# 128-row placements by 0/1 weights, and a first attention loop that goes one unit at a time

## The edit

The strip's weights are laid out four times, each with ones in its own 32 rows and zeros in the rest, so that each placement is a product over 128 rows. The three further copies are made on GpSimd from a row mask that comes with the constants. The loop steps by one unit, and each step has two score products, the two products of maxima of the unit 12 ahead, and the products by values of the unit two back. The other steps keep their place, now counted in units, and ScalarE copies a job's output always after the second Exp of the next job's second unit.

```diff
@@ def _(pool) @@
+            pool.wait_ge(ld_more, 16)
+            for g in range(1, G):
+                pool.tensor_scalar(place[:, g * 5 * P:(g + 1) * 5 * P], w0[:, W_PLACE:W_MORE],
+                                   w0[:, W_GROUP + g:W_GROUP + g + 1], None, ALU.mult).then_inc(place_rest, 1)
@@ def place_rows(n) @@
-                dst, at, rows = placed_bank(n), slice(a * QN, (a + 1) * QN), slice(g * STRIP, (g + 1) * STRIP)
+                dst, at, first = placed_bank(n), slice(a * QN, (a + 1) * QN), g * 5 * P
                 if b is None:
-                    mm = pe.matmul(dst, place[rows, 4 * P:5 * P], kk[rows, at], start=True, stop=True)
+                    mm = pe.matmul(dst, place[:, first + 4 * P:first + 5 * P], kk[:, at], start=True, stop=True)
                 else:
-                    pe.matmul(dst, place[rows, b * P:(b + 1) * P], q_hi[rows, at], start=True, stop=False)
-                    mm = pe.matmul(dst, place[rows, (2 + b) * P:(3 + b) * P], q_lo[rows, at], start=False, stop=True)
+                    hi, lo = first + b * P, first + (2 + b) * P
+                    pe.matmul(dst, place[:, hi:hi + P], q_hi[:, at], start=True, stop=False)
+                    mm = pe.matmul(dst, place[:, lo:lo + P], q_lo[:, at], start=False, stop=True)
@@ def place_group(g) @@
+                pe.wait_ge(place_rest, g)
@@ the loop @@
-            for n in range(-AHEAD, NU + 2, 2):
-                work, ahead = 0 <= n < NU, n + AHEAD < NU
-                if work:
+            for n in range(-AHEAD, NU + 2):
+                if 0 <= n < NU:
                     scores(n, 0)
                     scores(n, 1)
-                if ahead and n > -AHEAD:
+                if 2 - AHEAD <= n < NU - AHEAD:
                     maxima(n + AHEAD)
-                elif n >= 2 and not ahead:
+                if n >= 2:
                     outputs0(n - 2)
-                if work:
-                    scores(n + 1, 0)
-                if ahead and n > -AHEAD:
-                    maxima(n + 1 + AHEAD)
-                if work:
-                    scores(n + 1, 1)
-                if ahead and n >= 2:
-                    outputs0(n - 2)
-                if n >= 2:
-                    outputs0(n - 1)
-                j = (n + 4) // KB
-                if -AHEAD <= n < -AHEAD + 6:
+                j, k = (n + 3) // KB, n - (NU - AHEAD)
+                if n % 2 and n < 6 - AHEAD:
                     place_group((n + AHEAD) // 2 + 1)
...
-                if n >= -4 and n % KB == 4 and j < JOBS:
+                if n >= -3 and n % KB == 5 and j < JOBS:
                     max_T(j)
@@ ScalarE's loop @@
-                    if n > KB and (n % KB, a) == ((2, 0) if n - n % KB < NU - AHEAD - 2 else (1, 1)):
+                    if n > KB and (n % KB, a) == (1, 1):
                         heads_out(n // KB - 1)
@@ def _(dve) @@
-            dve.tensor_copy(place[:], w0[:, W_PLACE:W_MORE]).then_inc(place_set, 1)
+            dve.tensor_scalar(place[:, 0:5 * P], w0[:, W_PLACE:W_MORE], w0[:, W_GROUP:W_GROUP + 1], None,
+                              ALU.mult).then_inc(place_set, 1)
```

More of the change, by code:

```diff
@@ L54 @@
 W_MORE = W_PLACE + 5 * P
+W_GROUP = W_MORE + PAIRS + 1
+W_END = W_GROUP + G
 PLACED = 6 * G
@@ L124, in build @@
         early = ExitStack()
-        w0, place = sb("w0", [P, W_MORE + PAIRS + 1], F32, early), sb("place", [P, 5 * P], F32R, early)
+        w0, place = sb("w0", [P, W_END], F32, early), sb("place", [P, G * 5 * P], F32R, early)
         rows3, rows_r = sb("rows3", [3, S + P], F32, early), sb("rows_r", [3, S + P], F32R, early)
@@ L206, in build @@
         ld_x, ld_we = [sem(f"ld_x{n}") for n in range(NQ)], [sem(f"ld_we{n}") for n in range(4)]
-        const_set, place_set, rows_set, w1_scaled, wk_set = (
-            sem(n) for n in ("const_set", "place_set", "rows_set", "w1_scaled", "wk_set"))
+        const_set, place_set, place_rest, rows_set, w1_scaled, wk_set = (
+            sem(n) for n in ("const_set", "place_set", "place_rest", "rows_set", "w1_scaled", "wk_set"))
         dft_a, dft_a_sb, dft_m, dft_m_sb, dft_c, dft_c_sb = (
@@ L732, in _ @@
             pe.wait_ge(ld_more, 16)
-            for n in range(-AHEAD, NU + 2, 2):
-                work, ahead = 0 <= n < NU, n + AHEAD < NU
-                if work:
+            for n in range(-AHEAD, NU + 2):
+                if 0 <= n < NU:
                     scores(n, 0)
                     scores(n, 1)
-                if ahead and n > -AHEAD:
+                if 2 - AHEAD <= n < NU - AHEAD:
                     maxima(n + AHEAD)
-                elif n >= 2 and not ahead:
+                if n >= 2:
                     outputs0(n - 2)
-                if work:
-                    scores(n + 1, 0)
-                if ahead and n > -AHEAD:
-                    maxima(n + 1 + AHEAD)
-                if work:
-                    scores(n + 1, 1)
-                if ahead and n >= 2:
-                    outputs0(n - 2)
-                if n >= 2:
-                    outputs0(n - 1)
-                j = (n + 4) // KB
-                if -AHEAD <= n < -AHEAD + 6:
+                j, k = (n + 3) // KB, n - (NU - AHEAD)
+                if n % 2 and n < 6 - AHEAD:
                     place_group((n + AHEAD) // 2 + 1)
-                if n == -6:
+                if n == -5:
                     values0()
@@ L759, in _ @@
                     sim_norms()
-                if n == -4:
+                if n == -3:
                     pe.wait_ge(sim_root, 1)
@@ L776, in _ @@
                     place_rows(21)
-                if n == -2:
+                if n == -1:
                     pe.wait_ge(placed_act, placed(19))
@@ L781, in _ @@
                     place_rows(23)
-                k = n - (NU - AHEAD)
-                if k in (0, 2):
+                if k in (1, 3):
                     heads_T(k // 2, 0)
-                elif k == 4:
+                elif k == 5:
                     att_T(0)
-                elif k == 8:
+                elif k == 9:
                     project_T0(0)
-                elif k == 10:
+                elif k == 11:
                     u_products(0)
@@ L1530, in constants @@
     first = (slope.view(np.uint32) & np.uint32(0xFFFFF000)).view(np.float32)
-    more = np.zeros((P, 5 * P + PAIRS + 1), np.float32)
+    more = np.zeros((P, 5 * P + PAIRS + 1 + G), np.float32)
     for g in range(G):
@@ L1547, in constants @@
         more[g * STRIP + DH:g * STRIP + 2 * DH, 5 * P + PAIRS] = -1.0
+        more[g * STRIP:(g + 1) * STRIP, 5 * P + PAIRS + 1 + g] = 1.0
     rows01 = np.zeros((2, 2 * DH, QN), np.uint16)
```

## The program it belongs to

```python
x = _layernorm(x + _L0_attn_ref(x, Wq, Wk, Wv, Wo), axis=-1)   # 16 heads of 8, 4 key/value heads
q = (x @ Wq).reshape(b, s, H, HD).transpose(0, 2, 1, 3)
...
attn = jnp.einsum('bhqd,bhkd->bhqk', q, k) * scale
attn = attn + slopes[None, :, None, None] * rel[None, None, :, :]
attn = jax.nn.softmax(attn, axis=-1)
out = jnp.einsum('bhqk,bhkd->bhqd', attn, v)
```

## Baseline

| what | before |
| --- | --- |
| median of 3 runs | 385.51 us (384.99 to 388.18) |
| the profiled execution's own time | 388.89 us |
| its span on the slowest core, core 6 | 386.7 us |
| spans of the 8 cores | 377.4 us (core 4) to 386.7 us (core 6) |
| TensorE busy | 342.2 us, 88% |
| VectorE busy | 265.3 us, 69% |
| ScalarE busy | 204.5 us, 53% |
| mean granted clock of TensorE, core 4 and core 6 | 0.905 and 0.869 |

### One profiled run, no edit

How to read it: one execution, slowest core, us unless ns; L and a number is a source line. 1 busy time by engine, 2 the same in 40 slices (tenths; PEclk the granted TensorE clock), 3 DMA queues, 4 the chain that set the end, 5 groups by cost and what they waited for, 6 DMA issues and landing times.

```text
span 386.7 us, 7006 instructions; the slowest of 8 cores (377.4 to 386.7 us)
## 1 busy us (share of the span) xinstructions
PE 342.2 (88%) x2716; PEld 220.2 (57%) x2716; DVE 265.3 (69%) x439; ACT 204.5 (53%) x433; POOL 84.6 (22%) x139
## 2 busy tenths in 40 slices
PE   8899999999999999999999986536985799999692
PEld 5458454454445545454445443325764799999591
DVE  0654268889898988888896023467646678888756
ACT  3361567878787887878787841130542022333321
POOL 1003100444443333000000021350005114533103
PEclk9655559999999999999999996585798689999987
DMA  7391000000000000000000050087000000000000
GB/s 160 106 285 81 1 0 3 1 3 3 3 3 2 3 1 3 3 1 3 3 1 2 3 108 3 0 190 140 5 3 2 1 0 2 0 3 3 0 0 14
DMA packets 7863, 11.06 MB, mean 29 GB/s; under 512 B 1555, under 2 KB 6675, under 8 KB 7318
## 3 DMA queue, kind: packets, MB, share of 16 engines
q1 hardware_dynamic: 7296, 9.20, 9.9%
q0 software_dynamic: 384, 1.05, 1.2%
q10 hardware_dynamic: 150, 0.36, 0.3%
HBM read 7.14 MB, written 0.13 MB: 19 GB/s over the span
## 4 chain that ended last, share of the span: by engine, by line
PE 70%; ACT 11%; DVE 9%; DMA 5%; issue 3%; SPq 1%; POOL 1%; POOLq 0%; DVEq 0%; ACTq 0%
PE ps_lo L647 17%; PE ps_lo L635 16%; ACT probs L1112 8%; PE ps_hi L613 3%; PE ps_hi L935 3%; PE ps_hi L937 3%; PE ps_hi L936 3%; DMA w<-w_in 2%; PE ps_lo L548 2%; PE ps_lo L935 2%; PE ps_lo L549 2%; PE ps_lo L937 2%; PE ps_lo L936 2%; DMA k_rep<-qk_p 1%; PE ps_hi L824 1%
## 5 line engine op out<-in xcount | busy, mean ns | idle before, releaser
L1258 DVE TENSOR_REDUCE mx<-ps_hi 128x2 f32<-128x1024 f32 x128 | 151.0, 1221 | 39.4 <-PE ps_hi L613 37.9
L1112 ACT ACTIVATE probs<-ps_lo 128x512 f32<-128x512 f32 x256 | 134.1, 605 | 32.6 <-PE ps_lo L635 32.6
L635 PE MATMUL ps_lo<-q,k 64*128 64x512 f32 x256 | 89.7, 483 | 4.1 <-ACT q L1051 0.9
L647 PE MATMUL ps_lo<-probs,v_all 128*32 128x256 f32 x1024 | 70.6, 389 | 0.0
L635 PEld LDWEIGHTS ps_lo<-q,k 64*128 64x128 f32 x256 | 36.7, 188 | 57.7 <-ACT probs L1112 42.8
L613 PE MATMUL ps_hi<-k,q 64*128 64x512 f32 x256 | 59.6, 443 | 0.0
L647 PEld LDWEIGHTS ps_lo<-probs,v_all 128*32 128x32 f32 x1024 | 26.3, 109 | 27.9 <-ACT probs L1112 11.1
L613 PEld LDWEIGHTS ps_hi<-k,q 64*128 64x128 f32 x256 | 31.3, 202 | 6.0 <-issue 4.1
L1454 DVE SCALAR_TENSOR_TENSOR tok<-ps_hi,w_rt,tok 128x256 f32<-128x256 f32 (+1 forms) x64 | 29.0, 509 | 6.2 <-PE ps_hi L937 5.5
L444 POOL TENSOR_SCALAR mx_parts<-mx_whole 128x8 fp32r<-128x8 f32 x16 | 3.7, 233 | 130.3 <-DVE mx_whole L1265 65.9
L935 PE MATMUL ps_hi<-w_hi,op_hi 128*128 128x256 f32 (+1 forms) x84 | 25.7, 306 | 0.0
(11 more groups left out here) (274 smaller groups left out, 454.6 us busy)
## 6 DMA issues: line engine op xcount, KB each, us to landing
w_raw<-w_exp SPq DMA_DIRECT2D x4, 1024.0 KB, 12.0
q_rep<-qk_p SPq DMA_DIRECT2D x12, 128.0 KB, 5.1
k_rep<-qk_p POOLq DMA_DIRECT2D x8, 128.0 KB, 4.4
x0T<-x_t SPq DMA_DIRECT2D x2, 256.0 KB, 4.3
q<-mrow SPq DMA_DIRECT2D x32, 4.0 KB
q_rep<-seg_rows SPq DMA_DIRECT2D x2, 256.0 KB, 4.5
k_rep<-seg_rows SPq DMA_DIRECT2D x2, 256.0 KB, 5.0
k_rep<-qk_p SPq DMA_DIRECT2D x4, 128.0 KB, 5.3
```

What stands on the lines that cost most here:

```text
L635: pe.matmul(score0_bank(n, s), k0[rows, k_at:k_at + P], q0[rows, q_at:q_at + QN], start=True, stop=True, tile_position=(s * BAND, 0)).then ...
L647: mm = pe.matmul(o_bank()[32 * r:32 * r + 32, 0:OW], v_all[:, at:at + 32], probs[:, n % P_RING, r * OW:(r + 1) * OW], start=(kb == 0), sto ...
L1112: act.activation(probs[:, n % P_RING, a * QN:(a + 1) * QN], score0_bank(n, a), ACT.Exp).then_inc(s0_free, 1)
L1258: dve.reduce_max(mx0[:, j % 2, c, :, i], max0_banks(m).rearrange("p (h n) -> p h n", h=2), AX_X).then_inc(max0_done, 1)
```

## Timing with the edit

New time over old: 0.9519, so faster.

| what | before | after |
| --- | --- | --- |
| median of 4 runs each | 386.23 us | 367.43 us |
| ratio, 95% interval | | 0.9519 (0.9452 to 0.9587) |
| the profiled execution's own time | 388.89 us | 370.13 us |
| its span on the slowest core | 386.7 us (core 6) | 368.3 us (core 5) |
| spans of the 8 cores | 377.4 to 386.7 us | 360.7 to 368.3 us |

The kernel is 18.8 us faster by the medians. ScalarE copies 16 rows of maxima, one for each job, and these copies are good marks: on core 0 the first comes 10.8 us earlier, the stretch from the first to the last is 12.1 us shorter (168.6 to 156.5 us, so 11.24 to 10.43 us a job on average), and 1.6 us are lost behind it.

A forecast was written before the change was run, and what follows sets the result against it. The prediction took TensorE's half clock to bound the stretch before the loop and a cycle, not a full engine, the loop. It summed 385.5 - 5 (clock) - 7.5 (loop) to 373 us, range 363 to 384 us.

The forecast's parts named there:

- the direction: Whole kernel: faster by over 1% at 0.74, within 1% at 0.18, slower by over 1% at 0.08.
- The clock's term: Between about 13 and 56 us: full clock from about 20 us on saves 8 us, chance 0.6, expected 5 us.
- the price of a placement group: Before the loop: 4.0 us against about 2.75 us of ScalarE copies; ScalarE-bound at full clock, 1 us on each of three.
- The sign that the prediction went by: Core 4 had full clock for part of 20 to 40 us, at 128-row products, and ended 9 us before core 6.
- The loop's size: In the loop: a job of eight units takes 10.3 against 10.85 us, 0.55 us on 14 jobs, 8 us.
- a cycle over ScalarE's Exp: In the old loop: 2.66 us a pair from values (1.0 us), score, Exp, score awaiting its bank, values; no full engine.
- VectorE would bind afterwards: In the new loop: VectorE, back to back at 1.18 us a unit, should bind, giving 1.22 us a unit.
- The round trip: In the loop: 2.98 us from the transpose of the maxima's row to the next job's scores, barely covered, becomes a wait.
- The way to the slower side: In the loop: a bank wait each unit outweighs shorter pieces, 1.42 us a unit, clock still low, kernel at 392 us.

## Looking back

### Why the direction was right, and two of the terms were not

**The main cause.** The larger part of the gain is TensorE's clock ahead of the loop. With the 128-row placements alone the kernel took 374.9 us against 385.8 us (ratio 0.9704, 11.4 us); with the loop's new order alone it took 379.05 us (ratio 0.9839, 6.2 us). Before, TensorE was busy for 34.08 of the 35 us between 15 and 50 us on core 0 at a granted clock of 0.50, which is 1.2 GHz; after, the clock there was 1.00, 2.4 GHz, and it did 217 matmuls in that time in place of 103.

**The clock's term was right in kind and too small.** The prediction gave the full clock a chance of 0.6, and 8 us if it came: 6 us ahead of the loop and 2 us in its first units. It came on all cores, with gaps of some microseconds. On core 0 the placements alone brought the first copied row of maxima from 41.8 to 32.9 us, and shortened the fifteen jobs behind it from 168.6 to 164.2 us, so 8.9 and 4.4 us in place of 6 and 2. The two add up to 13.3 us, of which 12.4 us are left in that core's span. One reason is the start: the prediction let the clock come up at about 20 us, and before, it had fallen on seven cores between 11 and 13 us. The other is the price of a placement group: 1 us was summed on each of three, and the distance from one to the next went from 4.0 us to 2.3 and 2.7 us. The sign that the prediction went by was also weak: core 4, with the full clock for part of 20 to 40 us, ended 9 us before core 6, but at the first row of maxima it was only 2.2 us ahead (40.4 against 42.6 us), and 6.7 us of the lead came about behind the last row.

**How the clock fell and came back.** Before, TensorE stood idle for 1.0 to 2.2 us ahead of the first placement on seven cores, and was at half clock by the first products of maxima, when only three 32-row placements had run. On core 3, with no such wait, it fell at 16.7 us, among the placements. It was back for good only between 50 and 57 us. After the change a wait of 1.7 us on core 6 was followed by the same fall, but there the clock was back at 14.3 us, under 128-row placements; seven cores, with waits of at most 1.1 us, kept it. In these traces, then, the wait goes with an early fall, and the rows with how long the clock stays down. Core 6 from 12 to 16 us, before and after (columns: window, length, busy and count of TensorE, its weight loads, VectorE, ScalarE and GpSimd, clock, DMA share, GB/s):

```profile
12.00:14.00 2.00, 2.00 (x4) 0.38 (x3) 1.34 (x2) 0.69 (x1) 0.21 (x1) 0.64 0.00 0
14.00:16.00 2.00, 2.00 (x6) 1.10 (x5) 1.14 (x2) 0.93 (x2) 0.00 (x0) 0.50 0.00 0
```

```profile
12.00:14.00 2.00, 2.00 (x4) 0.38 (x3) 1.34 (x2) 0.62 (x2) 2.00 (x2) 0.50 0.33 14
14.00:16.00 2.00, 2.00 (x9) 0.98 (x8) 1.67 (x2) 1.44 (x3) 1.54 (x2) 0.93 0.09 16
```

The gain isn't whole: after the change too the clock was 0.50 from 25 to 30 us on cores 1 and 3, with TensorE busy for all 5.00 us; it had fallen at about 24 us, among products of 128 rows and 32 or 128 columns. What makes it fall there was not tried.

**That the rows of the placements bring the clock was an inference, and is now shown.** With each placement cut to the 64 rows around its strip, columns and count unchanged, the clock between 15 and 50 us was 0.50 on one core, 0.65 on two and 0.77 to 0.85 on five, and the kernel took 374.27 us, between the 379.05 us of 32 rows and the 367.4 us of 128. The Trainium skill, page "TensorE: Matmul & The Clock Gate", section "What's actually happening", has the clock set by how busy the engine was recently. By that rule 32-row placements, with TensorE 97% busy on core 0, would have been as good as 128-row ones, and the change would have brought only the loop's 6 us; in this case the measurement differs from it, and with placements of 32 rows and maxima of 64 the busy engine stayed at half clock. Products of 64 rows don't keep it down as such: in the loop, where they run two at a time between values over 128 rows, the clock was 1.00 in both kernels (from 64 to 204 us before, from 64 to 185 us after).

**The loop's size was nearly right, and its mechanism wrong.** The prediction said that the pair of units was a cycle over ScalarE's Exp and not a full engine, and that VectorE would bind afterwards at 1.22 us a unit. The unit is 1.24 us and a job 10.4 us against 10.9 us at full clock; but both steps of the argument fail:

- VectorE doesn't bind. With its reductions cut from 1.22 to 0.69 us, a unit stayed at 1.24 us. With the products by values cut to half their columns, a unit fell to 1.18 us, a job to 9.8 us and the kernel to 357.1 us. TensorE's stream binds, and VectorE's 1.18 us is the next limit.
- The wait for the Exp was 0.10 us of the pair's 2.66 us. With half of the values moved ahead of the score that waited, the wait was gone and the pair took 2.70 us; that kernel took 384.59 us, as values also began to wait for the copy of the job's output, 0.48 us a job.

What the order saves is TensorE's own time, and the traces give it in parts. Four 64-row products in one run, two in each band of rows, take 0.67 us until the values begin; values take 0.57 us for one unit, or 1.00 us for two in one run.

| order on TensorE, two units | parts, us | sum, us |
| --- | --- | --- |
| before: seven products, the wait, one score alone, values of two | 1.14 + 0.10 + 0.42 + 1.00 | 2.66 |
| before, half of the values ahead of the last score | 1.14 + 0.57 + 0.42 + 0.57 | 2.70 |
| before, the last score with its neighbour | 1.24 + 0.66 + 1.00 | 2.90 |
| after: four products and values, twice | 2 x (0.67 + 0.57) | 2.48 |

The lone score is what the old order paid for: eight products take 1.14 + 0.42 = 1.56 us there and 2 x 0.67 = 1.34 us now, which with the wait's 0.10 us outweighs the 0.14 us that the values cost more in two pieces. These parts are read from the traces and add up; no run changed the pairing of the scores alone. Why the score had to stand alone is the ring of three banks: the fourth score of a pair needs the bank of the first, 1.24 us later, and where it was put with its neighbour everything waited for that. Unit by unit, the values of another unit fill just this time. Putting a unit's maxima between its two scores changed nothing (367.49 us), so it is the balanced run of four that counts, not which product has which neighbour. The Trainium skill, page "TensorEngine Tiling (Array Packing)", section "Key Properties", says that different tiles can work in parallel, and that a change of tiling mode drains the engine. The traces agree with both: one of the four column strips left out of the values saved 0.01 us, and the values in two runs cost 0.14 us more than in one.

**The round trip was taken for a wait.** The prediction took the 2.98 us from the transpose of the maxima to the next job's first score as a fixed length, 0.54 us longer than two units of 1.22 us, and let each job wait for it, 10.3 us in all. But before, the score at its end was also due by TensorE's own order. After, the same stretch is 2.88 us on core 5 (118.54 to 121.42 us), of which the transpose and two units fill 2.78: the wait is 0.1 us a job, and the transpose's own part 0.2 us. Another 0.2 us, in which values wait for the copy of the job's output, the prediction left out. So a job is five plain units, one with the transpose, one with the wait for the copy and one with that for the round trip: 5 x 1.235 + 1.43 + 1.43 + 1.34 = 10.4 us. A wait taken too long and one left out nearly cancelled, and that the loop's size came out near is luck.

**The sum.** 373 us were predicted and 367.4 us measured, inside the range. The clock's term was 5 us (8 us at a chance of 0.6) and measured 11.4 us; the loop's was 7.5 us, by a mechanism that wasn't there, and measured 6.2 us. The way to the slower side, 1.42 us a unit from a wait each unit, didn't come about.

### What to carry to other kernels

Where TensorE is fully busy at half its clock, look at how many rows its products cover, not only at how busy it is: padding a short contraction with zero rows gave the clock back here, and cost TensorE nothing: where both kernels had the full clock, a placement group took 2.04 us from one pair of maxima to the next over 32 rows (before, core 3, 13.12 to 15.16 us) and over 128 (after, core 0, 13.44 to 15.48 us). In a loop that mixes tilings, write down TensorE's order as runs, and count which product stands alone on its rows; balance the runs before looking for waits. And before a new order is said to be bound by an engine, take some of that engine's work away: here 43% less of VectorE's time on the maxima changed nothing, while fewer columns on TensorE did.

### What the runs showed of the hardware that wasn't expected

The clock on the way to the end differs from core to core. In the profiled execution after, the same eight products of the Fourier block, between 212 and 221 us, ran at full clock on four cores and at half on four; two of them, core 0 and core 4:

```profile
L694 PE MATMUL ps_lo<-cm,zT x8: 379/379/483, 212.3 to 213.9; 128*128 128x256 f32 x8
```

```profile
L694 PE MATMUL ps_lo<-cm,zT x8: 634/634/797, 213.0 to 216.1; 128*128 128x256 f32 x8
```

(Columns: shortest, median and longest in ns, first and last start.) The four cores with 379 ns needed 172.4 to 173.2 us from the last row of maxima to the end, the four with about 634 ns 176.2 to 176.8 us. So some 4 us of a core's span are decided behind the last row; the eight products themselves are 1.5 us of them (3.1 against 1.6 us from the first start to the last). Since the slowest of eight cores makes the time, one core at half clock is enough to pay for it. What made the clock fall on one core and not on another in that stretch was not tried.

Also not expected: in the loop after the change core 5 had the clock down once more, 0.77 from 35 to 40 us and 0.55 from 40 to 45 us, during the first units with their long run of 64-row products, and took 10.67 us a job on average where the others took 10.43 to 10.46 us. That core was the slowest.
